# ScalarE makes half of the 16-bit one-hot rows of the experts' high places

## What was changed

ScalarE gets 16 quarters of four chunks (0, 1, 2 and 6) for each tile. A quarter takes four tokens: for each an absolute difference between the places and the pick's high place, then one operation over all four, relu(1 - difference), which is 1 where they are equal. `HIGH_AT` names the step of each quarter, counted from the tile's own steps; ScalarE takes a quarter after its other work of that step. VectorE leaves those four comparisons out and keeps all else. In these chunks the 128 places of a token are contiguous; in the others two tokens are interleaved. TensorE waits for one more semaphore.

```diff
+HIGH_ON_ACT = (0, 1, 2, 6)
+HIGH_AT = (-3, -2, -2, -1, -1, 0, 0, 1, 2, 3, 4, 7, 18, 19, 19, 20)
...
+            def high_quarter(u, quarter):
+                k, part = HIGH_ON_ACT[quarter // 4], quarter % 4
+                if quarter == 0:
+                    act.wait_ge(s_selc, u + 1)
+                if part == 0:
+                    need(act, s_s, NCH * u + k - 1)
+                for m in range(4 * part, 4 * part + 4):
+                    i = sc.activation(v(oh_a[k % 2], m * P, (1, P), n=SEL),
+                                      v(iota_e16, 0, (2, P), n=SEL), ACT.Abs, bias=v(neg_hi, k * CH + m, (1, 1), n=SEL))
+                i.then_inc(s_far, 1)
+                act.wait_ge(s_far, len(HIGH_AT) * u + quarter + 1)
+                o = v(oh_a[k % 2], 4 * part * P, (1, 4 * P), n=SEL)
+                sc.activation(o, o, ACT.Relu, bias=1.0, scale=-1.0).then_inc(s_high, 1)
...
                             need(act, s_oh, NCH * t)
+                            need(act, s_high, len(HIGH_AT) * t)
                             sc.copy(hi_t[:, :], v(ps_s[0], 0, (1, P), n=SEL))
+                            sc.activation(neg_hi[:, :], v(ps_s[0], 0, (1, P), n=SEL), ACT.Copy, scale=-1.0)
...
                             sc.activation(v(gh, q * 512, (1, 512)), ps_h[:, :], ACT.Gelu).then_inc(s_gelu, 1)
+                        for u, q in high_at(turn, jt):
+                            high_quarter(u, q)
...
-                ve.tensor_tensor(all_places(oh_a[k % 2], P), places(P), over_places(hi_t, k, P), ALU.is_equal)
+                if k not in HIGH_ON_ACT:
+                    ve.tensor_tensor(all_places(oh_a[k % 2], P), places(P), over_places(hi_t, k, P), ALU.is_equal)
...
                 pe.wait_ge(s_oh, NCH * u + k + 1)
+                by_act = k in HIGH_ON_ACT
+                if by_act:
+                    pe.wait_ge(s_high, len(HIGH_AT) * u + 4 * (HIGH_ON_ACT.index(k) + 1))
...
+                    if by_act:
+                        lhs = v(oh_a[k % 2], m * P, (1, P), n=SEL)
+                    else:
+                        lhs = v(oh_a[k % 2], (m // 2) * 2 * P + m % 2, (2, P), n=SEL)
```

More of the change, by code:

```diff
@@ L303, in build @@
         w2_t = sb("w2_t", P, F16, SEL)
+        neg_hi = sb("neg_hi", P, F32, SEL)
         oh_a = [sb(f"oh_a{i}", CH * P, F16, SEL) for i in range(2)]
@@ L419, in build @@
         s_oh = sem("s_oh")
+        s_far = sem("s_far")
+        s_high = sem("s_high")
         s_s = sem("s_s")
@@ L822, in scores_in, with high_at @@
                 sc.copy(v(scores, 512 * half, (1, 512)), tile_bank(u)[:, :]).then_inc(s_scores, 1)
+            def high_quarter(u, quarter):
[11 more added lines that the diff above has]
+                sc.activation(o, o, ACT.Relu, bias=1.0, scale=-1.0).then_inc(s_high, 1)
+            def high_at(turn, jt):
+                return [(u, q) for u, gone in ((turn.t - 1, 0), (turn.t, 1)) if u in range(tiles)
+                        for q, at in enumerate(HIGH_AT) if at == jt - JT * gone]
             for turn in turns():
@@ L1750, in weights @@
                     o = v(ps_s[k % 2], m * ER, (1, ER))
-                    lhs = v(oh_a[k % 2], (m // 2) * 2 * P + m % 2, (2, P), n=SEL)
+                    if by_act:
+                        lhs = v(oh_a[k % 2], m * P, (1, P), n=SEL)
+                    else:
+                        lhs = v(oh_a[k % 2], (m // 2) * 2 * P + m % 2, (2, P), n=SEL)
                     at = (m // 2) * 2 * ER + m % 2
```

## What the kernel has to compute

```python
scores = softmax(vals, axis=-1)                 # (tokens, 8 heads, 10 picks)
h = einsum('bsd,bshkd->bshk', x, W_down[expert_idx])
h = gelu(h) * scores
out = einsum('bshk,bshkd->bsd', h, W_up[expert_idx])
...
S = S * exp(w) + (S @ kk) * b + v * k           # the recurrence, one step for each token
y = S @ r
```

## The kernel as it stood

| | |
|---|---|
| median of 3 runs | 1334.93 us (1326.65 to 1336.89) |
| profiled execution, its own time | 1331.95 us |
| its span on the slowest core | 1330.2 us |
| TensorE busy, matmul | 1120.5 us (84%) |
| VectorE busy | 1134.1 us (85%) |
| ScalarE busy | 353.8 us (27%) |
| GpSimd busy | 914.2 us (69%) |
| chain that ended last | VectorE 40%, TensorE 32%, GpSimd 11% |
| VectorE idle before its multiplication of `ps_u`, all on TensorE | 75.6 us in 53 of 256 steps |
| granted TensorE clock, mean of the core | 0.876 |

### Its profile

One profiled execution on the slowest core, in us unless ns is written; L12 is line 12 of the kernel. 1 busy time (PEld: TensorE's weight loads), 2 busy tenths in 40 slices (PEclk: granted clock), 3 DMA queues, 4 the chain that ended last, 5 costly groups with the idle time before them and its releaser, 6 DMA issues.

```text
span 1330.2 us, 23488 instructions; the slowest of 8 cores (1313.8 to 1330.2 us)
## 1 busy us (share of the span) xinstructions
PE 1120.5 (84%) x8198; PEld 932.1 (70%) x8198; DVE 1134.1 (85%) x3578; ACT 353.8 (27%) x871; POOL 914.2 (69%) x1164
## 2 busy tenths in 40 slices
PE   3478799988988799978998898979998899888587
PEld 2356677867777687867786777768786777776575
DVE  2898999998999989999999999998999897775025
ACT  1314222150415131341315031513124131500003
POOL 0036779777878778787878787877868788787100
PEclk9756988987899879998899899997998789969767
DMA  9200101010101001010101010100101010100340
GB/s 305 81 31 18 33 2 51 14 38 19 42 23 35 23 13 51 2 48 10 42 23 39 19 43 23 31 27 13 41 9 38 19 39 15 39 11 7 122 151 32
DMA packets 81430, 53.96 MB, mean 41 GB/s; under 512 B 53408, under 2 KB 78112, under 8 KB 80288
## 3 DMA queue, kind: packets, MB, share of 16 engines
q1 hardware_dynamic: 81312, 52.47, 13.7%
HBM read 41.97 MB, written 10.49 MB: 39 GB/s over the span
## 4 chain that ended last, share of the span: by engine, by line
DVE 40%; PE 32%; POOL 11%; issue 10%; ACT 5%; DMA 1%; SPq 1%; DVEq 0%; POOLq 0%; ACTq 0%
PE ps_f L1580 8%; PE ps_a L1580 8%; PE ps_h L1580 7%; PE ps_u L1580 7%; DVE ring L1557 5%; DVE t_kk L1540 4%; DVE ps_u L1546 4%; POOL zr L716 3%; POOL t_dvk L741 3%; POOL t_dvk L747 2%; PE ps_s L1580 2%; POOL zr L712 2%; DVE scores L1205 2%; DVE topi L1162 1%; DVE gh L1300 1%
## 5 line engine op out<-in xcount | busy, mean ns | idle before, releaser
L741 POOL TENSOR_TENSOR t_dvk<-ring,decay 128x384 f32<-128x384 f32 x256 | 230.4, 900 | 196.7 <-DVE ring L1557 196.6
L1580 PE MATMUL ps_u<-t_kk,cst 128*128 128x384 f32 x512 | 251.2, 576 | 103.3 <-DVE t_kk L1540 101.8
L1580 PEld LDWEIGHTS ps_f<-zr,cst 128*128 128x128 f32 x2048 | 264.3, 207 | 18.9 <-issue 4.2
L1580 PE MATMUL ps_f<-zr,cst 128*128 128x96 f32 x2048 | 267.6, 290 | 0.0
L716 POOL TENSOR_TENSOR zr<-ring,r_t 128x256 f32<-128x256 f32 x256 | 215.3, 856 | 0.0
L1546 DVE TENSOR_TENSOR ps_u<-ps_u,behind 128x384 f32<-128x384 f32 x256 | 141.8, 554 | 75.8 <-PE ps_u L1580 75.6
L1580 PEld LDWEIGHTS ps_u<-t_kk,cst 128*128 128x128 f32 x512 | 86.9, 208 | 135.8 <-DVE t_kk L1540 130.8
L747 POOL TENSOR_TENSOR t_dvk<-t_dvk,vk 128x128 f32<-128x128 f32 x256 | 160.2, 626 | 24.8 <-POOL t_dvk L741 0.9
L1580 PEld LDWEIGHTS ps_h<-xh,wdown 128*128 128x128 f32 x1024 | 133.4, 208 | 37.4 <-ACT gh L946 32.4
L1580 PE MATMUL ps_h<-xh,wdown 128*128 128x128 f32 x1024 | 139.7, 294 | 21.0 <-ACT gh L946 20.9
L1540 DVE TENSOR_TENSOR t_kk<-ring,ps_k 128x384 f32<-128x384 f32 x256 | 139.6, 545 | 3.8
(11 more groups left out here) (274 smaller groups left out, 1706.2 us busy)
## 6 DMA issues: line engine op xcount, KB each, us to landing
vk<-v_scratch SPq DMA_DIRECT2D x128, 128.0 KB
x_in<-in_x SPq DMA_DIRECT2D x16, 256.0 KB, 2.8
wdown<-in_down SPq DMA_DIRECT2D x1, 4096.0 KB, 25.0
wup<-in_up SPq DMA_DIRECT2D x1, 4096.0 KB, 36.5
zr<-kept SPq DMA_DIRECT2D x3, 1024.0 KB, 7.7
cst<-in_params SPq DMA_DIRECT2D x1, 2651.5 KB, 10.7
kept_v<-xxx SPq DMA_DIRECT2D x16, 128.0 KB, 1.9
kept<-yr SPq DMA_DIRECT2D x32, 64.0 KB, 2.0
```

Of the source, the lines that this page charges most:

```text
L741: gp.tensor_tensor(v(t_dvk, 0, *STATE), state_after(j - 1), of_step(decay[turn.par], j), ALU.mult).then_inc(s_pd, 1)
L1580: return te.matmul(o, lhs, rhs, start=first, stop=last)
```

## Expected

The recurrence of 256 steps, alternating VectorE and TensorE, was taken to set the pace. Per tile 1.75 + 0.1 + 0.1 - 0.6, about 1.3 us, over eight tiles 11 us, gave 1324 us, range 1306 to 1338.

## On the chip

Run time went down by 0.62%.

The changed kernel takes 1322.0 us (median of 21 runs) against 1331.86 us (median of 21 runs). The ratio is 0.9938, with a 95% interval of 0.9924 to 0.9952: faster by 0.6%, about 8 us. The forecast was 1324 us. Medians are of all runs, ratios leave out those in which the cores of one die had a lower clock throughout; so the medians lie 9.9 us apart and the ratio gives 8 us.

What follows compares the result with a forecast made beforehand.

Steps and rivals of the forecast that it cites:

- The late gelu: Step 7's quarter on ScalarE, about 1.6 us, delays a gelu TensorE awaits; swallows 0.7 us and some 0.6 us more.
- Chunk 0: Ahead of a tile: TensorE idles 1.85 us around its comparison; about 1.75 us a tile should come back.
- Chunk 1: Step 5: TensorE's late ps_u ends past the rest of VectorE's work, so only about 0.1 us comes back.
- Chunk 2: Step 8: could give 0.7 us were it alone, but the late gelu swallows that.
- Chunk 6: Step 21: meets a late ps_u of TensorE, as in step 5, so about 0.1 us.
- the way to a slower kernel: A quarter costs 2.1 us or more, late gelu 2 us a tile, ScalarE's round-start copies late: about 1341 us.

## Afterwards

### Why the prediction was right in its total, and in which terms it was wrong

The forecast was 1324 us, 11 us less than before, in a range of 1306 to 1338 us. Measured were 1322.0 us and a ratio of 0.9938, 8 us less. The outcome's main cause was named beforehand, though not its size: VectorE was relieved of 51 us of comparisons, and most of the gain was given back because a sixteenth of ScalarE's new work, a quarter of a chunk in step 7 of each tile, made a gelu late for which TensorE already waited. With that quarter alone moved to step 14 (a tile's steps are counted from 0 to 31), the kernel took 1297.4 us, a ratio of 0.9745. So the change holds about 34 us, and the one quarter costs 25 of them. Put by itself into the kernel before, it made that 12 us slower. The total came out near because terms erred in opposite directions, and that is luck.

- **The late gelu: right in mechanism, sized too small.** It was given a quarter of 1.6 us and a loss of 1.3 us a tile (it "swallows chunk 2's 0.7 us and some 0.6 us more"). The quarter took 1.92 us (553.79 to 555.71). TensorE's idle time rose from 2.88 to 4.70 us in each of the 56 cases (seven tiles on eight cores; the first tile has no such wait). That alone is 1.8 us, nearly the quarter's whole length, and not 1.3. The 16 passes through TensorE's array behind the wait then took 3.63 us in the mean and not 2.75: another 0.9 us, for which the sum had no term. Step 10 grew from 5.12 to 7.57 us in the mean of eight tiles. Moving the quarter away gave 24.6 us, 3.1 us a tile. The prediction slid the old timeline along by the quarter's length and read it in one tile, in which the 16 passes had the full clock, 2.05 us; they had it in 21 of the 56 cases before the change and in none after it. In the tile read, the granted clock over them fell from 1.00 to 0.54. The Trainium skill, page "TensorE: Matmul & The Clock Gate", Part 1, says that an idle array falls back to 1.2 GHz and that sustained work brings it to 2.4 GHz; the trace agrees with a fall behind idle time, 1.00 during the 4.7 us and 0.54 in the 3.5 us after them.
- **But the clock there is not a loss that can be had back by itself.** With 15 products of TensorE whose result nothing uses put into the wait, and the gelu still late, the kernel took 1324.4 us, no better than the change. With 26, which overran the wait by 1.0 us, the clock behind the wait was 1.00 and the 16 passes took 1.95 us, yet the kernel took 1335.4 us: its steps 19 to 21 met a low clock again and took 14.0 us, not 12.5. What paid was ScalarE in time.
- **Chunk 0: right at first, then partly lost.** 1.75 us a tile was forecast. In each tile but the last, step 30 went from 6.20 to 4.50 us, 1.70 us. Step 31 then grew from 4.08 to 4.80 us. There a VectorE product of two SBUF tiles, 0.29 us before, now begins beside GpSimd's `t_dvk` and ends only after it. These rows are the changed kernel's timeline:

```profile
652.66 0.86 POOL L746 TENSOR_TENSOR t_dvk<-ring,decay 128x384 f32<-128x384 f32 x1
652.71 0.97 DVE L1132 TENSOR_TENSOR ps_k<-neg_a,kk 128x128 f32<-128x128 f32 x1
```

  The mean of that product over the kernel went from 288 to 584 ns, in these two groups of before and after:

```profile
L1101 DVE TENSOR_TENSOR ps_k<-neg_a,kk 128x128 f32<-128x128 f32 x16 | 4.6, 288 | 0.0
```

```profile
L1132 DVE TENSOR_TENSOR ps_k<-neg_a,kk 128x128 f32<-128x128 f32 x16 | 9.3, 584 | 0.0
```

  It is part of why VectorE's busy time fell by 43 us and not by 51. The Trainium skill, page "SBUF — State Buffer", section "Who interferes with whom", says that a VectorE instruction with two SBUF inputs contends with a GpSimd instruction that reads SBUF, and that the port pair they share is an exclusive lock; the 0.97 us beside 0.86 us agree with it. No run here moved the two apart, so the cause of this 0.7 us is argued and not shown.
- **Chunk 1: 0.1 us was forecast.** Step 5, in which its comparison stood, grew from 4.94 to 5.11 us in the mean, and step 6 shortened from 4.95 to 4.79; no gain.
- **Chunk 2: 0.7 us, then lost.** Steps 8 and 9 did shorten, by 0.33 and 0.27 us in the mean, and step 10 took it back as forecast.
- **Chunk 6: wrong, 0.1 us a tile was forecast.** Alone on ScalarE it brought 8.7 us, 1331.2 to 1322.5, as much as the whole change; taken out of the kernel with the moved quarter it cost 8.1 us. What failed was to read one tile for all, as with the late gelu. In that tile the clock was full in steps 19 to 21 (1.00 in the window 612.10 to 624.50); in four of the six middle tiles of that core it was 0.59 to 0.65, and the same three steps took 14.6 to 17.5 us and not 12.4. Less work on VectorE shortened step 21 at either clock, and the low clock also came less often.
- **The clock of steps 19 to 21** therefore carries part of the measured gain. Together they took 13.94 us before and 12.51 us after, 1.4 us a tile. Why it stays high there in the changed kernel was not settled. The kernel with step 7's quarter alone shortened steps 20 and 21 as well, by 1.26 us, with no work taken from them, so it does not hang only on what is in them.
- **The gain is one of the slow cores and slow tiles.** Over the runs compared whose cores are on record, the slowest core's span fell from 1329.1 to 1320.0 us and the mean of the eight cores from 1320.5 to 1316.1; the fastest stayed at 1312.7 and 1312.8. The six middle tiles took 144.7 us each in the mean before and 143.4 after. That is the 1.3 us a tile of the forecast, but not saved in every tile alike: 12 of those 48 tiles before, with the full clock in step 10 and in steps 19 to 21, took 142.5 us in the mean, below the least of the changed kernel's, 143.2. Against such tiles the change as it was made saved nothing. With the quarter in step 14 the 48 tiles took 140.0 us in the mean.

Of the way to a slower kernel, a late gelu at 2 us a tile with copies of ScalarE late at the start of a round, the first half did come about: step 10 alone grew by 2.46 us, with a quarter of 1.92 us and not the 2.1 that was asked for it. The second did not: steps 0 and 2 kept their lengths within 0.1 us. What kept the total near was what the other terms had left out, steps 19 to 21 above all.

### What to carry to other kernels

An engine that is busy 27% of the time can still have stretches with no gap in them. Work given to it has to be put where a chain through it has slack, and one misplaced piece in sixteen took about seven tenths of this gain (24.6 of 34 us). Where another engine already waits for that chain, add the new piece's whole length to the wait and look at the granted clock behind it. And read a step in several tiles and cores before pricing it: one tile with a full clock hid what a whole chunk was worth (8 us), and that the passes behind the gelu were already slow in most tiles.

### What the runs showed of the hardware that was not expected

- An absolute difference of 80 x 128 16-bit values with a bias for each partition took 388 ns alone on ScalarE, a cast of the same size out of PSUM 251 ns. Four in a row took 1.26 us, so they overlap in part. The Trainium skill, page "ScalarE: Activation LUTs", section "What ACT_TABLE_LOAD costs", gives about 280 ns + 0.833 ns a column for a bias that is read from a tile; for 128 columns that makes an estimate of 387 ns, and the trace agrees with 388.
- The functions Abs and Relu between those of other tables brought no table load: a core has 81 loads of 1283 ns before and after.
- 52 passes of 128 x 128 (26 products of 32-bit values) took 5.97 us at full clock, 0.115 us a pass and two passes a product.
- Behind one and the same idle time of 2.88 us, the same 16 passes ran at 2.4 GHz in 21 of 56 cases of one execution (2.05 us) and wholly or partly at 1.2 GHz in 35 (2.46 to 3.79 us).
- The six middle tiles of the changed kernel last 143.2 to 143.5 us each on all eight cores; those of the kernel before last 141.0 to 148.8 us. Where the clock falls in each tile alike, the tiles are alike.
